# One drive product put ahead of a scan in VectorE's order, in a state-space layer

**Profiler page.** The page is one execution under the profiler, slowest core; times in us unless marked ns, Lnnn a source line. Parts: engine busy times, 40 slices in busy tenths (PEclk is TensorE's granted clock), DMA queues, the critical chain, the costliest instruction groups (busy, mean ns, idle before and its releaser), DMA issues. The chain is left out here.

```text
span 3951.1 us, 34661 instructions
## 1 busy us (share of the span) xinstructions
PE 3655.9 (93%) x8780; PEld 1520.5 (38%) x8780; DVE 3750.3 (95%) x3409; ACT 2937.1 (74%) x4422; POOL 3278.0 (83%) x1542
## 2 busy tenths in 40 slices
PE   7999999899999999999999999999999999999998
PEld 3444444333333333333333333333333333333333
DVE  7778787999999999999999999999999999999998
ACT  3454554788777788888888878888888888887785
POOL 2221222899999999999999999999999999999998
PEclk9999999999999999999999999999999999999999
DMA  4142324888889888988889988899888898998886
GB/s 113 33 130 57 108 73 151 322 341 341 340 344 353 344 342 348 349 346 338 347 347 344 352 352 345 343 351 347 347 339 346 346 346 347 352 351 340 343 345 254
DMA packets 203159, 1181.08 MB, mean 299 GB/s; under 512 B 30960, under 2 KB 31760, under 8 KB 68816
## 3 DMA queue, kind: packets, MB, share of 16 engines
q1 hardware_dynamic: 200128, 1177.64, 78.3%
q10 hardware_dynamic: 2832, 1.23, 0.1%
HBM read 1144.03 MB, written 34.73 MB: 298 GB/s over the span
## 5 line engine op out<-in xcount | busy, mean ns | idle before, releaser
L1547 POOL TENSOR_TENSOR read<-state,bc_all 128x1024 f32<-128x1024 f32 x1024 | 2399.4, 2360 | 127.6 <-DVE state L1611 97.7
L1611 DVE TENSOR_TENSOR_SCAN state<-decays,p_drive 128x1024 f32<-128x1024 f32 x1024 | 2297.8, 2274 | 35.2 <-ACT p_drive L1446 12.2
L1316 PE MATMUL p_y<-read,ident 128*128 128x512 f32 x4096 | 1920.5, 602 | 12.8 <-POOL read L1547 12.8
L1438 ACT ACTIVATE decays<-dt,wa 128x496 f32<-128x496 f32 x2048 | 1337.1, 703 | 122.1 <-DVE state L1611 119.7
L1316 PEld LDWEIGHTS p_y<-read,ident 128*128 128x128 f32 x4096 | 766.2, 191 | 987.6 <-issue 841.8
L1598 DVE TENSOR_TENSOR p_drive<-bc_all,p_dtx 128x1024 f32<-128x1024 f32 x768 | 906.3, 1210 | 0.0
L1564 POOL TENSOR_TENSOR pool_drive<-dtx,bc_all 128x1024 f32<-128x1024 f32 x256 | 602.4, 2353 | 4.4 <-DMA bc_all<-bc_scratch 4.2
L766 POOL TENSOR_TENSOR pad<-map_all,xc 128x512 f32<-128x512 f32 x96 | 139.5, 1483 | 519.1 <-DMA map_all<-map_scratch 455.3
L1446 ACT COPY p_drive<-pool_drive 128x1024 f32<-128x1024 f32 x256 | 260.8, 1019 | 271.5 <-DVE state L1611 271.5
L1312 PE MATMUL p_y<-xconv,d_diag 128*128 128x512 f32 x256 | 145.1, 649 | 204.2 <-DVE gated L1621 204.2
L556 PE MATMUL p_conv<-pad,wm 128*128 128x512 f32 x576 | 267.6, 600 | 1.2 <-issue 0.8
(11 more groups left out here) (162 smaller groups left out, 3215.7 us busy)
## 6 DMA issues: line engine op xcount, KB each, us to landing
bc_all<-bc_scratch SPq DMA_DIRECT2D x1024, 1024.0 KB, 7.2
map_all<-map_scratch SPq DMA_DIRECT2D x48, 512.0 KB, 5.7
norm_rows<-xn SPq DMA_DIRECT2D x32, 280.0 KB, 5.6
norm_in<-norm_rows SPq DMA_DIRECT2D x64, 140.0 KB, 8.1
norm_in<-norm_rows SPq DMA_DIRECT2D x64, 139.8 KB, 8.3
fresh<-in_x SPq DMA_DIRECT2D x32, 256.0 KB, 6.6
x<-in_x SPq DMA_DIRECT2D x32, 256.0 KB, 3.5
mid_x<-x SPq DMA_DIRECT2D x32, 256.0 KB, 6.5
```

Of the source, the lines that this page charges most:

```text
L1316: nc.tensor.matmul(p_y[:], ident[:], read[:, s % DEEP, :], start=False, stop=(s == N - 1)).then_inc(y_added, 1)
L1438: nc.scalar.activation(decays[:, s % DEEP, :].rearrange("p (q t) -> p q t", t=SIDE)[:, :, 1:], dt[b][:, :, 1:], ACT.Exp, scale=wa[m][:, s: ...
L1547: nc.gpsimd.tensor_tensor(read[:, s % DEEP:s % DEEP + 2, :], state[:, s % DEEP:s % DEEP + 2, :], bc_all[s // CHUNK][:, :, 1, :], ALU.mult) ...
L1611: nc.vector.tensor_tensor_scan(state[:, at:at + 2, :].rearrange("p s n -> p (s n)"), decays[:, at:at + 2, :].rearrange("p s n -> p (s n)") ...
```

**Starting point.**

- median of 3 runs: 3948.51 us (3946.25 to 3951.95)
- the profiled execution: its time, its span: 3952.92 us, 3951.1 us
- VectorE busy: 3750.3 us, 95%
- TensorE busy: 3655.9 us, 93%
- GpSimd busy: 3278.0 us, 83%
- ScalarE busy: 2937.1 us, 74%
- scan, 1024 of them: 2274 ns each; 35.2 us idle before them
- drive product on VectorE, 768 of them: 1210 ns each; 0.0 us idle before them
- read on GpSimd, 1024 of them: 2360 ns each; 127.6 us idle before them, 97.7 of it ended by a scan

**Computes.**

```python
def step(h, inp):
    dt_t, B_t, C_t, u_t = inp
    dA = jnp.exp(dt_t[:, :, None] * A)                                 # decays
    h = dA * h + dt_t[:, :, None] * B_t[:, None, :] * u_t[:, :, None]  # drive
    y = jnp.einsum('bes,bs->be', h, C_t)                               # read, summed over 16 states
    return (h, y)
...
y = ys.transpose(1, 0, 2) + xc * Dvec
y = y * jax.nn.silu(z)                                                 # gate
return jnp.einsum('ble,de->bld', y, out_w)
```

**Change tried.** In the first half of a unit (but for the first unit, which has no gate product), the drive of the fourth pair is made directly after the gate product, ahead of the third pair's scan, and no longer between the third and fourth scans. The second half keeps its order.

```diff
                 if half == 0 and before:
                     apply_gate(u - 1, 1 - b, before)
-                scan_pair(u, p + 2)
-                make_drives(u, p + 3)
+                    make_drives(u, p + 3)
+                    scan_pair(u, p + 2)
+                else:
+                    scan_pair(u, p + 2)
+                    make_drives(u, p + 3)
                 scan_pair(u, p + 3)
```

**Forecast.** VectorE was taken to set the second stage's pace; 127 units times 0.17 us of hand-over are 21 us off, less 2 us for TensorE's slack, giving 3929 us, 8 in 10 between 3924 and 3946.

**After the run.** Faster: a run takes 0.54% less time than it did.

The changed kernel took 3930.1 us (median of 6 runs, 3928.43 to 3934.59), the kernel before 3950.45 us (6 runs): a ratio of 0.9946, 95% interval 0.9932 to 0.996, or 20 us off.

The account below looks back on a forecast made before the run.

Parts of the forecast that it names:

- 21 us less 2: Second stage: 127 units times 0.17 us saved are 21 us, with 2 us taken off for TensorE's nearly used-up slack.
- VectorE sets the pace: Second stage: VectorE runs each unit's scans, drives and gate product with no idle time that another engine ends.
- The hand-over costs 0.17 us: First half, fourth drive to its scan: 1.29 us start to start, against 1.12 us a drive where two stand together.
- Dependence is the whole of the 0.17 us: Fourth drive to its scan: the 0.17 us was put down to the dependent hand-over, which the change removes.
- The second half keeps its gap: Second half of each unit: order unchanged, so only the first half's gap goes, 0.17 us in 127 units.
- The late third read: GpSimd's third read is postponed by about 1.1 us, takes over 0.63 us of idle time; last read ends 0.5 us later.
- TensorE's slack is nearly used up, 2 us off the gain: TensorE's last adds end 0.67 us before the gate; the later reads nearly use that up, so 2 us come off.
- The way to a loss that the prediction named: Late third read delays GpSimd and TensorE, the gate waits some 0.4 us every unit, about 3978 us; slower 0.12.

**Why the prediction was right, and which of its steps were not.**

The time was forecast as 3929 us (3924 to 3946) and measured as 3930.1. The main cause is that in the first half of a unit VectorE's scan no longer waits for the drive directly ahead of it: from the start of the drive to the start of the scan are 1.13 us for 1.29, in 127 units. That the forecast is only 1 us off is partly luck: 21 us less 2 were forecast, and in the profiled executions the units gave 24 us and the first stage took 2 back. Step by step:

**VectorE sets the pace: right, but not without waits.** The prediction said that no other engine makes VectorE idle. The ordinary units bear that out: they repeat at 25.19 us before, 25.00 us after. But nine units of the kernel before waited 1.31 us for ScalarE's copy of a drive, about 13 us in all; its page showed it, as 12.2 us of idle time ahead of the scans that ScalarE ended. It did no harm to the sum, because the kernel after loses as much in other, shorter waits. The prediction did not work that out, and it is luck: with other waits and orders, the gate product in its old place, the same sum was anything from nothing to 42 us. What sets it stays open.

**The hand-over costs 0.17 us: right in size, and the main cause.** A drive followed directly by a scan that waits for it takes 1.29 us from start to start; in the changed kernel, where the scan behind it waits for older work, 1.13 us, which is 0.16 us less. The whole moved stretch, from the gate product to the next pair of drives, is 0.19 us shorter (8.26 us for 8.45), and 126 units make 24 us. That the wait is the cause is shown by one edit: with the changed order kept, and the scan made to wait also for the drive directly ahead, which it doesn't read, drive to scan rose to 1.26 us and the kernel to 3944.9 us; with the same wait set to an older drive drive to scan was 1.13 us and the kernel took 3930.3 us. So 14.6 of the 20 us are the wait for the instruction directly ahead, without any use of its data.

The Trainium skill, "VectorE: DVE Perf Modes", section "The DRAIN you can't avoid", says that a semaphore after each of eight chained copies cost nothing over one after the last. Here every drive and scan raises a semaphore in all runs, so no run tests that; what cost 0.13 us is the next instruction's wait for it, and for such a wait the measurement decides.

**Dependence is the whole of the 0.17 us: not quite.** With the wait put back the moved stretch took 8.39 us for the old order's 8.45: 0.13 us a unit had come back, 0.06 us had not. About 0.03 us of that is drive to scan, 1.26 us for 1.29; the added wait stood first among that scan's waits, the old order's own wait second. That the place matters is shown by the old order with each scan's wait for its drive merely put ahead of its waits for decays and reads: drive to scan fell from 1.29 to 1.24 us and the kernel took 3926.6 us, 25 us less than the kernel before and less than the changed one. About half of those 25 us were the long waits for ScalarE, which disappeared for a reason that stays open. The other 0.02 to 0.03 us are steps between scans (6.56 us for three in a row, 2.20 and 4.38 us for one and two apart); their cause stays open.

**The second half keeps its gap: right.** There the drive to scan still takes 1.30 us. With the move made there too, the kernel took 3934.0 us: the gap only went from between the drive and the scan behind it (1.14 us) to between the drive and the scan ahead of it (2.38 us, where that scan's step was 2.20), since no gate product stands between those.

**The late third read: right.** GpSimd's third read starts 4.16 us after the gate product, about 1.1 us later than before; the idle time moved to it (0.58 us); the last read begins about 0.5 us later, 19.3 us after the gate product for 18.8 (2032.39 and two reads of some 2.32 us, less 2017.75).

**TensorE's slack is nearly used up, 2 us off the gain: wrong, and harmless.** The prediction took TensorE's slack ahead of the gate from one unit, 0.67 us, and expected about 0.5 us of it to go. That unit is of the kind with the least: the slack was 0.67, 1.13, 1.19 and 0.72 us in turn, and became 0.45, 0.58, 0.59 and 0.45 us. So it shrank by 0.2 to 0.6 us, most where there was most of it, and no gate waited. The 2 us that were taken off had no sum behind them. As many were lost elsewhere, by chance: the first stage of this execution ended 2 us later. In six other kernels with the same first stage the second stage's first scan began anywhere from 692.1 to 697.8 us, so that is scatter.

The way to a loss that the prediction named, a gate that comes late by TensorE, didn't occur here. What a late gate can cost is shown in another way: in the old order with the gate product itself put behind the fourth drive, 3.3 us later, the kernel took 4629.8 us: ScalarE waited for the output product up to 7.5 us, and a scan 5 us for ScalarE in every unit.

**What to carry to other kernels.**

On an engine that sets the pace, look at the step from one start to the next, not at busy time: where an instruction waits for the one directly ahead, put an independent instruction between them, and make sure that the one moved up doesn't itself wait for its new neighbour. Before moving work, try the order of the waits: it cost nothing here and gave more than the move (3926.6 us for 3930.1), though about half of that came from long waits that vanished unexplained. The two together were not tried. A filler that other engines wait for, such as the gate product here, can cost far more than the gap when it is moved.

**What the runs showed of the hardware.**

A scan's wait for the drive directly ahead, as the first of its waits, cost VectorE 0.11 us where the scan reads that drive (1.24 us for 1.13) and 0.12 to 0.13 us where it does not. A drive's wait for the scan directly ahead cost about 0.18 us (2.38 for 2.20 us). A wait for something long ended cost nothing that shows (3930.28 for 3930.1 us). The wait for the drive as second of a scan's three waits instead of first cost another 0.05 us (1.29 for 1.24 us). Where nothing holds it, the next instruction starts about 0.09 us before the record of the one ahead ends (a drive of 1.22 us from 2018.33, the scan at 2019.46).
